# Local attention's values in halves of the TensorE array, its row sums in quarters, and two expert half-steps more at four places of a loop

## The chip, the cores and the metric

The kernel runs on one core of a Trainium2 chip. The metric is the device time of one execution in microseconds; before the change it is 1203.59 us (median of three runs, 1202.55 to 1213.24). All matmuls named below take fp32 operands unless said otherwise, and each such matmul stands in the trace as two records (two passes over its columns), so "x16" there is eight instructions.

## The reference, cut to what matters

The program is a small four-stage network over 8 sequences of 256 tokens, 128 wide: softmax cross attention with 16 heads of 8, a local transformer of two layers (8 heads of 64), a causal linear attention, and a mixture of 32 experts with 8 chosen per token. The change touches the local transformer's attention and the place of the experts' work. Local attention is, per layer and head, with windows of 64 keys looking at the window before:

```
sim  = einsum('bhwid,bhwjd->bhwij', 8 * q, k)      # masked to i-64 <= j <= i
attn = softmax(sim, axis=-1)
out  = einsum('bhwij,bhwjd->bhwid', attn, v)       # 64 values per head
```

The experts are `silu(x Wg + bg) * (x Wu + bu)`, times each token's weight for the expert, times `Wd`, summed over all 32 experts and one shared expert; the kernel takes them two at a time.

## The kernel before

**Turns.** The 8 sequences are taken in four turns of two (NB = 2). A turn has 512 tokens in four tiles of 128 (T = 4). Each of the five engines has its own program, written out by hand in the order in which it runs, and they meet by semaphores; there is no scheduler. What an engine does is in its source order, and an instruction that waits holds up all that stands behind it on its engine.

**Local attention.** Per layer there are 16 pairs (sequence, head); they are handled as eight groups g of two heads, four for each sequence. TensorE's order, for the four groups of one sequence, is a software pipeline (line 1057 on): `score_B(g)`, then `value_B(g - 1)`, then `back_B(g - 2)`.

- `score_B(g)` makes the transposed scores of the two heads, less each row's maximum, in two of three banks (lines 983, 988, 994). Line 994 runs its two heads in the two halves of the array's rows (64 each).
- ScalarE takes the exponential of each head's 320 columns into `PT` (line 1454).
- `value_B(g)` (lines 1008, 1009) multiplies by the values. The 65th column of `lv` is 1, so the 65th row of the output is the softmax's sum. The head's output is 65 partitions by 256 queries; one head after the other.
- ScalarE copies the 65 x 512 result out of PSUM (`raw_B`, line 1422), TensorE transposes it back in four pieces of 65 x 128 (`back_B`, line 1022), and VectorE divides (`quotient_B`, line 1861 a reciprocal, line 1863 a product).

VectorE's order in the same stage is written out: `rotated(m)` puts the rotary embedding on eight tiles (q and k of four token tiles), `scaled(m)` norms them, `maxima` takes the row maxima, and the quotients stand between these. `rotated(7)` ends with a bound on the sums of squares (line 1836), for which ScalarE's `inverse(3)` waits (lines 1381, 1384); that one stands in ScalarE's order between the exponentials of group 2 and of group 3. After the first sequence's groups TensorE transposes q and k of the second (`turned(4)` to `turned(7)`, line 948), and after the second's it goes on to the first chunk of the feed-forward layer (`hidden`, line 1081) and to `o_turned` (line 1031), which waits for all quotients of the second sequence.

**Experts.** A turn's experts are done inside the next turn's first attention. An expert pair n is two half-steps, k = 2n (gate matmul, line 1187; tanh on ScalarE, line 1522; product with the token weights on VectorE, line 2041) and k = 2n + 1 (up matmul, line 1194, and the down matmul of the pair before, line 1200; lines 2049 and 2055 on VectorE). There are 35 half-steps. The attention loop has 17 rounds s (`score_A(s)`, line 796, and `value_A(s - 1)`, line 811); in round s, `experts(9 + s)` does all half-steps below 9 + s, so one per round, and what is left comes in a tail behind the loop (10 half-steps). The fourth turn's own experts come at the very end and have no attention beside them. `value_A` has four heads at a time in four groups of 32 columns of the array. The SyncE queue loads the token weights, each when a buffer is free, and then writes and reads the attention's result through DRAM.

Of the kernel before, what the change touches and what calls it, by code (L numbers as in the profile page):

```python
# [15 lines left out]
ALU = mybir.AluOpType  # L16
ACT = mybir.ActivationFunctionType
# [6 lines left out]
TPB = N // 128  # L24
# [79 lines left out]
def flamingo(nc, a, out):  # L104

    with ExitStack() as ctx:
# [106 lines left out]
        lv = sb("lv", [128, T, LH, LD + 1])  # L213
# [37 lines left out]
        gel, hid = (part(4608 + 1536 * n, 1536).rearrange("p (c n) -> p c n", c=len(HCH)) for n in range(2))  # L251
        lkT = part(0, 2048, arena2).rearrange("p (c n) -> p c n", c=4)
# [119 lines left out]
        s_l_reciprocal = sem("s_l_reciprocal", 16)  # L372
# [262 lines left out]
        def _(pe):  # L635
# [12 lines left out]
            def pair_turn(i):  # L648
# [184 lines left out]
                def attention(before):  # L833
# [92 lines left out]
                def local(before):  # L926

                    pe.wait_ge(s_local_weights, 16 * len(local_loads))
                    for l in range(LAYERS):
# [69 lines left out]
                        def value_B(g):  # L999
# [261 lines left out]
        def _(act):  # L1261
# [6 lines left out]
            def pair_turn(i):  # L1268
# [62 lines left out]
                def attention(before):  # L1331
# [13 lines left out]
                    for n in range(2 * PAIRS_A):  # L1345
# [5 lines left out]
                        if n % 2:  # L1351
                            experts(9 + n // 2)
# [12 lines left out]
                    experts(9 + PAIRS_A)  # L1365
# [9 lines left out]
                def local():  # L1375

                    for l in range(LAYERS):
# [9 lines left out]
                        def projected(t):  # L1387
                            for part in range(3):
# [3 lines left out]
                                if part == 2:  # L1392
                                    A(lv[:, t, :, 0:LD], src[:, :].rearrange("p (h d) -> p h d", h=LH), ACT.Copy)\
# [717 lines left out]
```

## Time and profile before

| what | us |
|---|---|
| median of three runs | 1203.59 |
| the profiled execution | 1203.48 |
| its span | 1201.5 |
| TensorE matmul busy | 1043.4 (87%) |
| VectorE busy | 745.6 (62%) |
| ScalarE busy | 541.1 (45%) |
| GpSimd busy | 233.0 (19%) |

The span is what the profile covers from the first to the last instruction. A busy TensorE here is one that has a matmul under way by the modelled ends, so the share is high even where it is not at its peak. The granted TensorE clock is 0.979 of full speed over the run. Times within the span are counted from its start. The profile's timeline rows give the start, the length and, in brackets, how long the engine was idle before and for whom.

### The profile page before, as it was taken

How to read it: one execution, taken by the hardware profiler on the slowest of the kernel's cores; microseconds unless marked ns; L12 is line 12 of the kernel's file. 1: busy time of each engine (PE TensorE's matmuls, PEld its weight loads, DVE VectorE, ACT ScalarE, POOL GpSimd, SP SyncE). 2: the span in 40 equal slices, each digit the busy share in tenths (PEclk: the TensorE clock that was granted, in tenths of full speed). 3: DMA queues.
4: the chain of work that ended last, by engine and by line, in shares of the span. 5: the costliest groups of instructions: out<-in, count | busy, mean ns of one | idle time of the engine just before them, and what ended most of it. 6: DMA issues, size and time to landing. Idle time of an engine off the chain costs nothing.

```text
span 1201.5 us, 17644 instructions
## 1 busy us (share of the span) xinstructions
PE 1043.4 (87%) x6700; PEld 610.0 (51%) x6700; DVE 745.6 (62%) x1556; ACT 541.1 (45%) x1059; POOL 233.0 (19%) x250
## 2 busy tenths in 40 slices
PE   5988888988998898888899889888889888889898
PEld 4445646653443564655343466565434356456433
DVE  6647375387855738448775755736785674763567
ACT  4364454534544355444353447443535334535222
POOL 1314032220003205032000412303100140322200
PEclk9899999999999999999999999999999999999879
DMA  8220000001121000000212000000111200000022
GB/s 240 50 37 1 1 1 1 1 1 56 47 59 30 1 2 1 1 1 3 68 49 44 27 1 1 2 1 0 38 46 55 35 1 1 1 1 1 1 90 62
DMA packets 60868, 31.72 MB, mean 26 GB/s; under 512 B 38189, under 2 KB 51184, under 8 KB 60784
## 3 DMA queue, kind: packets, MB, share of 16 engines
q1 hardware_dynamic: 59684, 30.42, 9.5%
q8 instruction: 54, 0.88, 0.3%
q14 instruction: 30, 0.25, 0.1%
q10 hardware_dynamic: 972, 0.16, 0.1%
q0 software_dynamic: 128, 0.01, 0.0%
HBM read 28.02 MB, written 2.36 MB: 25 GB/s over the span
## 4 chain that ended last, share of the span: by engine, by line
PE 64%; DVE 21%; ACT 11%; issue 4%; DMA 0%; SPq 0%; DVEq 0%; ACTq 0%
PE bank L1194 5%; PE bank L1187 4%; PE bank L1008 4%; PE bank L896 4%; PE bank L1081 4%; PE bank L1200 4%; PE bank L994 3%; PE bank L811 3%; PE bank L968 3%; PE bank L1039 3%; DVE mx L1848 2%; PE bank L1009 2%; PE bank L710 2%; PE bank L660 2%; PE bank L796 2%
## 5 line engine op out<-in xcount | busy, mean ns | idle before, releaser
L593 POOL TENSOR_TENSOR arena<-arena,rot 128x256 f32<-128x256 f32 x64 | 53.2, 832 | 561.3 <-ACT arena L1397 561.3
L1706 DVE TENSOR_REDUCE mx<-bank 128x2 f32<-128x512 f32 x128 | 81.7, 683 | 29.0 <-PE bank L768 28.5
L1349 ACT ACTIVATE PT<-bank 128x512 f32<-128x512 f32 x128 | 69.5, 595 | 65.7 <-PE bank L796 65.6
L896 PE MATMUL bank<-w_qkv,hT 128*128 128x512 f32 x192 | 88.7, 601 | 7.7 <-DVE hT L1734 5.1
L1522 ACT ACTIVATE arena<-bank,vhalf 128x512 f32<-128x512 f32 (+1 forms) x68 | 46.8, 688 | 104.5 <-PE bank L1187 104.5
L710 PE MATMUL bank<-cf 128*128 128x512 f32 x176 | 88.6, 609 | 0.0
L2041 DVE SCALAR_TENSOR_TENSOR arena<-bank,vcol,wb 128x512 f32<-128x512 f32 x64 | 48.0, 749 | 65.4 <-ACT arena L1522 54.3
L1454 ACT ACTIVATE PT<-bank 128x320 f32<-128x320 f32 x128 | 48.8, 433 | 64.9 <-PE bank L994 64.9
L1194 PE MATMUL bank<-nT,w_u 128*128 128x512 f32 x128 | 73.4, 657 | 1.9 <-DVE arena L2055 1.9
L1848 DVE TENSOR_REDUCE mx<-bank 128x2 f32<-128x384 f32 (+1 forms) x96 | 53.2, 597 | 33.7 <-PE bank L968 33.7
L1861 DVE RECIPROCAL rsum<-bank 128x4 f32<-128x4 f32 x64 | 11.5, 180 | 99.3 <-PE bank L1022 98.5
L1397 ACT ACTIVATE arena<-bank 128x512 f32<-128x512 f32 x64 | 37.8, 591 | 76.1 <-PE bank L896 76.0
L1187 PE MATMUL bank<-nT,w_g 128*128 128x512 f32 x128 | 71.7, 642 | 0.0
L1008 PE MATMUL bank<-PT,lv 128*65 128x192 f32 x256 | 65.5, 338 | 5.5 <-ACT PT L1454 5.5
L1667 DVE TENSOR_TENSOR arena<-arena,qk_in 128x512 f32<-128x512 f32 x64 | 49.8, 818 | 22.8 <-ACT qk_in L1384 22.8
L1200 PE MATMUL bank<-arena,w_d 128*128 128x512 f32 x120 | 61.5, 594 | 0.0
L896 PEld LDWEIGHTS bank<-w_qkv,hT 128*128 128x128 f32 x192 | 34.9, 190 | 52.0 <-issue 47.4
L607 POOL TENSOR_TENSOR arena<-kv_c 128x1024 f32<-128x1024 f32 x16 | 31.4, 1995 | 150.4 <-DVE hT L1734 150.4
L595 POOL TENSOR_TENSOR arena<-arena,rot 128x256 f32<-128x256 f32 x64 | 57.2, 894 | 0.0
L1081 PE MATMUL bank<-nT,w 128*128 128x256 f32 (+1 forms) x192 | 48.1, 387 | 6.9 <-DVE nT L1624 6.9
L2055 DVE SCALAR_TENSOR_TENSOR arena<-bank,vcol,arena 128x512 f32<-128x512 f32 (+1 forms) x68 | 51.0, 751 | 2.4
L1422 ACT ACTIVATE oraw<-bank 65x512 f32<-65x512 f32 x64 | 37.9, 592 | 28.1 <-PE bank L1009 28.1
(238 smaller groups left out, 2194.9 us busy)
## 6 DMA issues: line engine op xcount, KB each, us to landing
wb<-w_dram SPq DMA_DIRECT2D x128, 128.0 KB, 2.9
w_qkv<-in_L_ffn_wqkv SPq DMA_DIRECT2D x2, 768.0 KB
x_tok<-in_x SPq DMA_DIRECT2D x4, 256.0 KB, 3.0
c_tok<-in_ctx SPq DMA_DIRECT2D x4, 256.0 KB, 3.3
order_dram<-att SPq DMA_DIRECT2D x16, 64.0 KB, 4.1
x_tok<-order_dram SPq DMA_DIRECT2D x8, 128.0 KB, 2.1
out<-o_out SPq DMA_DIRECT2D x4, 256.0 KB, 2.3
w<-in_L_ffn_w SPq DMA_DIRECT2D x2, 341.0 KB
```

The costliest lines, as they stand in the source:

```text
L593: nc.gpsimd.tensor_tensor(qk_s[:, m, :, 0:h2], qk[:, m, :, h2:LD], tab[:, :, 0:h2].to_broadcast([128, LH, h2]), ALU.mult)
L595: nc.gpsimd.tensor_tensor(qk_s[:, m, :, h2:LD], qk[:, m, :, 0:h2], tab[:, :, h2:LD].to_broadcast([128, LH, h2]), ALU.mult)\
L710: mm(bank[to][:, :], mean, cf[:, 0:512], start=True, stop=True)
L896: mm(bank[proj[n % 6]][:, :], hT[:, :, :].rearrange("p b n -> p (b n)")[:, 128 * t:128 * t + 128], w_qkv[:, l, INNER * part:INNER * part + ...
L1008: mm(o[:, 0:192], lv[:, TPB * bb, h, :], P[:, 0:192], start=True, stop=True)
L1081: last = mm(bank[ffb[b][c]][0:w, N * half:N * half + N], w_1[:, l, at:at + w], nT[:, cols(b)], start=True, stop=True)
L1187: mm(bank[gates[n % len(gates)]][0:m, :], w, nT[:, :], start=True, stop=True).then_inc(s_e_gate, 1)
L1194: mm(bank[ups[n % len(ups)]][0:m, :], w, nT[:, :], start=True, stop=True).then_inc(s_e_up, 1)
L1200: mm(bank[0][:, :], w_d[:, n - 2, :], hm[:, (n - 1) % 2, :], start=False, stop=False).then_inc(s_e_down, 1)
L1349: A(PT[:, n % 4, :, :].rearrange("p a b -> p (a b)"), bank[5 + n % 2][:, :], ACT.Exp, scale=float(DH) ** -0.5).then_inc(s_a_exp, 1)
L1706: V.tensor_reduce(mx[:, t, 8 * e + 2 * pp:8 * e + 2 * pp + 2], bank[3 + e][:, :].rearrange("p (a k) -> p a k", a=2), AX_X, ALU.max).then_i ...
L1848: V.tensor_reduce(mx[:, TPB * bb + t, h0:min(h0 + 2 * per, H):2], bank[mring[n % 4]][:, 0:w * per].rearrange("p (h k) -> p h k", h=per), A ...
```

## The change

It has four parts. (1) `value_B(g)` puts the two heads' values (now 64 columns of `lv` each, no column of ones) into partitions 0 to 63 and 64 to 127 of one bank, so that the two heads stand in two halves of the array's columns. (2) For every second group (g odd), the sums of the last four heads are made by a product with 32 columns of ones, in four groups of 32 columns, into the other half of that bank. The exponentials of eight heads are kept, in place of four (`probs`). (3) `raw_B` copies 128 x 256 for g even and 128 x 512 for g odd; `back_B` transposes two or four pieces of 128 x 128; the quotients of two groups are taken together (`quotients_B`), each one reciprocal and two products, and in VectorE's order the first stands behind `rotated(7)` and `scaled(4)`, `scaled(5)`, no longer ahead of `rotated(7)`. (4) `experts(9 + s)` becomes `experts(9 + s + s // 4)` on all engines: rounds 4, 8, 12 and 16 have two half-steps, and the tail 6 instead of 10.

```diff
+        def reached(s):
+            return 9 + s + s // 4
...
-        lv = sb("lv", [128, T, LH, LD + 1])
+        lv = sb("lv", [128, T, LH, LD])
...
+        def probs(n):
+            n = n % 8
+            return PT[:, n, :, :].rearrange("p a b -> p (a b)")[:, 0:320] if n < 4 else part(320 * (n - 4), 320)
...
-                        experts(9 + s)
+                        experts(reached(s))
...
-                            for e in range(2):
-                                o, h = bank[g % 2][0:LD + 1, N * e:N * e + N], 2 * p + e
-                                P = PT[:, (2 * g + e) % 4, :, :].rearrange("p a b -> p (a b)")
-
-                                mm(o[:, 0:192], lv[:, TPB * bb, h, :], P[:, 0:192], start=True, stop=True)
-                                last = mm(o[:, 128:256], lv[:, TPB * bb + 1, h, :], P[:, 192:320],
-                                          start=False, stop=True, skip_group_check=True)
+                            o = bank[g % 2]
+                            for kt in range(2):
+                                w, q0 = 192 - 64 * kt, 128 * kt
+                                for e in range(2):
+                                    last = mm(o[64 * e:64 * e + 64, q0:q0 + w], lv[:, TPB * bb + kt, 2 * p + e, :],
+                                              probs(2 * g + e)[:, 192 * kt:192 * kt + w], start=kt == 0, stop=True,
+                                              skip_group_check=True)
+                            if g % 2:
+                                for kt in range(2):
+                                    w, q0 = 192 - 64 * kt, 256 + 128 * kt
+                                    for n in range(4):
+                                        last = mm(o[32 * n:32 * n + 32, q0:q0 + w], ones[:, 0:32],
+                                                  probs(2 * g - 2 + n)[:, 192 * kt:192 * kt + w], start=kt == 0, stop=True,
+                                                  skip_group_check=True)
                             last.then_inc(s_l_values, 1)
...
-                            for t in range(TPB):
-                                for e in range(2):
-                                    k = 2 * t + e
-                                    last = tr(bank[2 + g % 2][:, (LD + 1) * k:(LD + 1) * k + LD + 1],
-                                              oraw[0:LD + 1, g % 2, N * e + 128 * t:N * e + 128 * t + 128],
-                                              ident[0:LD + 1, 0:LD + 1])
+                            for at in range(0, 512 if g % 2 else 256, 128):
+                                last = tr(bank[2 + g % 2][:, at:at + 128], oraw[:, g % 2, at:at + 128], ident)
...
-                            A(oraw[0:LD + 1, g % 2, :], bank[g % 2][0:LD + 1, :], ACT.Copy).then_inc(s_l_values_out, 1)
+                            w = 512 if g % 2 else 256
+                            A(oraw[:, g % 2, 0:w], bank[g % 2][:, 0:w], ACT.Copy).then_inc(s_l_values_out, 1)
...
-                                if n >= 4:
-                                    act.wait_ge(s_l_values, of(s_l_values, base // 2 + (n - 4) // 2 + 1))
+                                if n >= 8:
+                                    act.wait_ge(s_l_values, of(s_l_values, base // 2 + 2 * (n // 4) - 2))
...
-                        def quotient_B(g):
...
+                        def quotients_B(g):
...
+                            sums = bank[3][:, 256:512].rearrange("p (t n x) -> p t n x", t=TPB, n=4)
+                            r = rsum[:, TPB * bb:TPB * bb + TPB, 2 * p:2 * p + 4]
+                            V.reciprocal(r.unsqueeze(3), sums[:, :, :, 0:1]).then_inc(s_l_reciprocal, 1)
...
+                            for e in range(2):
+                                src = bank[2 + e][:, 0:256].rearrange("p (t h d) -> p t h d", t=TPB, h=2)
+                                V.tensor_tensor(o_tok[:, TPB * bb:TPB * bb + TPB, 2 * (p + e):2 * (p + e) + 2, :], src,
...
-                        quotient_B(0)
                         rotated(7)
                         scaled(4, l)
                         scaled(5, l)
-                        quotient_B(1)
+                        quotients_B(0)
                         scaled(6, l)
                         scaled(7, l)
-                        quotient_B(2)
-                        quotient_B(3)
+                        quotients_B(2)
```

TensorE, local attention, groups 1 and 0 of a sequence: the values of group 1 and the transposes of group 0. Names: `PT` holds exponentials, `lv` the values, `cf` the constants (the ones, the identity), `oraw` the copied result; the last numbers are the output's partitions (or the stationary operand's columns) and columns. Before:

```order
L1008 MATMUL bank<-PT,lv 65x192
L1009 MATMUL bank<-PT,lv 65x128
L1008 MATMUL bank<-PT,lv 65x192
L1009 MATMUL bank<-PT,lv 65x128
L1022 MATMUL bank<-cf,oraw 128x65 x4
```

and now:

```order
L1017 MATMUL bank<-PT,lv 64x192 x2
L1017 MATMUL bank<-PT,lv 64x128 x2
L1024 MATMUL bank<-PT,cf 32x192 x4
L1024 MATMUL bank<-PT,cf 32x128 x4
L1036 MATMUL bank<-cf,oraw 128x128 x2
```

Four matmuls of the pair stand in two halves; eight more, in four quarters, follow for the sums, and two transposes of 128 stand where four of 65 were. For group 2 (even) the eight are not there.

VectorE, the same stage, from the end of `rotated(6)` on. Names: `qk_ss` are sums of squares, `rsum` the reciprocals, `arena` holds q, k and the result. Before:

```order
L1840 TENSOR_TENSOR arena<-arena 128x512
L1861 RECIPROCAL rsum<-bank 128x2x2
L1863 TENSOR_TENSOR arena<-bank,rsum 128x2x128
L1827 TENSOR_TENSOR arena<-arena,rot 128x512
L1832 TENSOR_REDUCE qk_ss<-qk_sq 128x8
L1836 TENSOR_SCALAR qk_ss<-qk_ss 128x16
L1840 TENSOR_TENSOR arena<-arena 128x512
L1667 TENSOR_TENSOR arena<-arena,qk_in 128x512 x2
```

and now:

```order
L1852 TENSOR_TENSOR arena<-arena 128x512
L1839 TENSOR_TENSOR arena<-arena,rot 128x512
L1844 TENSOR_REDUCE qk_ss<-qk_sq 128x8
L1848 TENSOR_SCALAR qk_ss<-qk_ss 128x16
L1852 TENSOR_TENSOR arena<-arena 128x512
L1679 TENSOR_TENSOR arena<-arena,qk_in 128x512 x2
L1873 RECIPROCAL rsum<-bank 128x2x4
L1877 TENSOR_TENSOR arena<-bank,rsum 128x2x128 x2
```

The quotient, which waits for TensorE's transposes, has moved behind `rotated(7)` (four rows) and the scaling of two tiles.

TensorE, round 4 of the first attention's loop in the second turn. Before:

```order
L796 MATMUL bank<-lq,arena 128x128 x8
L1187 MATMUL bank<-nT,w_g 128x512
L768 MATMUL bank<-arena,lq 128x256 x4
L811 MATMUL bank<-PT,arena 32x128 x8
L670 MATMUL bank<-cb,mx_p 128x128
```

and now:

```order
L805 MATMUL bank<-lq,arena 128x128 x8
L1199 MATMUL bank<-nT,w_g 128x512
L1206 MATMUL bank<-nT,w_u 128x512
L1212 MATMUL bank<-arena,w_d 128x512
L777 MATMUL bank<-arena,lq 128x256 x4
L820 MATMUL bank<-PT,arena 32x128 x8
L679 MATMUL bank<-cb,mx_p 128x128
```

The up and down matmuls of the same expert pair now follow its gate at once; they stood in the next round.

## Rows read from the trace of the kernel before

**Rows 1.** Page, part 4: the chain that ended last, shares by engine.

```profile
PE 64%; DVE 21%; ACT 11%; issue 4%; DMA 0%; SPq 0%; DVEq 0%; ACTq 0%
```

**Rows 2.** Timeline of TensorE, first sequence's groups, layer 0, second turn.

```profile
402.12 0.54 PE L1008 MATMUL bank<-PT,lv 128*65 128x192 f32 x2
...
403.26 0.43 PE L983 MATMUL bank<-cb 128*128 128x320 bf16 x2
...
404.47 0.54 PE L1008 MATMUL bank<-PT,lv 128*65 128x192 f32 x2
...
405.61 0.41 PE L1022 MATMUL bank<-cf,oraw 65*128 65x65 f32 x4
...
408.21 0.41 PE L1022 MATMUL bank<-cf,oraw 65*128 65x65 f32 x4
409.31 0.54 PE L1008 MATMUL bank<-PT,lv 128*65 128x192 f32 x2 [0.68 <-ACT PT L1454]
...
410.44 1.04 PE L948 MATMUL bank<-cf,arena 128*128 128x128 f32 x8
411.32 0.66 PE L1022 MATMUL bank<-cf,oraw 65*128 65x65 f32 x8
411.81 1.04 PE L948 MATMUL bank<-cf,arena 128*128 128x128 f32 x8
```

**Rows 3.** Timeline of ScalarE, the same stretch.

```profile
404.58 0.77 ACT L1454 ACTIVATE PT<-bank 128x320 f32<-128x320 f32 x2 [0.52 <-PE bank L994]
...
408.14 0.22 ACT L1381 ACTIVATE qk_lg<-qk_ss 128x16 f32<-128x16 f32 x1 [1.74 <-DVE qk_ss L1836]
...
408.51 0.74 ACT L1454 ACTIVATE PT<-bank 128x320 f32<-128x320 f32 x2
```

**Rows 4.** Timeline of VectorE, the same stretch.

```profile
402.34 0.68 DVE L1840 TENSOR_TENSOR arena<-arena 128x512 f32<-128x512 f32 x1
406.06 0.18 DVE L1861 RECIPROCAL rsum<-bank 128x4 f32<-128x4 f32 x1 [3.05 <-PE bank L1022]
...
407.93 0.17 DVE L1836 TENSOR_SCALAR qk_ss<-qk_ss 128x16 f32<-128x16 f32 x1
...
410.37 1.28 DVE L1667 TENSOR_TENSOR arena<-arena,qk_in 128x512 f32<-128x512 f32 x2
```

**Rows 5.** Windows, L811 alone: stretch, length, matmul busy (records under way), loads, clock.

```profile
334.48:334.54 0.06, 0.05 (x4) 0.05 (x8) 1.00 0.36 137
...
334.48:334.89 0.41, 0.40 (x16) 0.38 (x16) 1.00 0.68 195
```

**Rows 6.** Windows, L994 alone, the scores of one pair.

```profile
403.77:403.82 0.05, 0.04 (x2) 0.05 (x2) 1.00 0.00 0
...
403.77:404.29 0.52, 0.51 (x8) 0.52 (x8) 1.00 0.12 32
```

**Rows 7.** Timeline of TensorE, end of the second sequence's groups.

```profile
434.08 0.41 PE L1022 MATMUL bank<-cf,oraw 65*128 65x65 f32 x4
434.93 0.46 PE L1022 MATMUL bank<-cf,oraw 65*128 65x65 f32 x4 [0.44 <-ACT oraw L1422]
...
436.58 1.04 PE L1031 MATMUL bank<-cf,arena 128*128 128x128 f32 x8
```

**Rows 8.** Timeline of VectorE, the same place: the last quotient.

```profile
435.64 0.42 DVE L1863 TENSOR_TENSOR arena<-bank,rsum 128x256 f32<-128x256 f32 x1
```

**Rows 9.** Timeline of TensorE, the experts' tail behind the attention loop, second turn.

```profile
349.08 1.02 PE L1187 MATMUL bank<-nT,w_g 128*128 128x512 f32 x2
349.93 1.02 PE L1194 MATMUL bank<-nT,w_u 128*128 128x512 f32 x2
350.79 1.02 PE L1200 MATMUL bank<-arena,w_d 128*128 128x512 f32 x2
...
355.05 1.02 PE L1187 MATMUL bank<-nT,w_g 128*128 128x512 f32 x2
```

**Rows 10.** Windows, rounds 4 to 7: PE, PEld, DVE, ACT, POOL, clock, DMA.

```profile
312.51:324.15 11.64, 11.13 (x129) 4.96 (x126) 9.48 (x18) 6.33 (x12) 0.00 (x0) 1.00 0.13 45
```

More of the change, by code:

```diff
@@ L371, in flamingo @@
         s_l_values_turned = sem("s_l_values_turned", 16)
-        s_l_reciprocal = sem("s_l_reciprocal", 16)
+        s_l_reciprocal = sem("s_l_reciprocal", 8)
         s_l_normalised = sem("s_l_normalised", 16)
@@ L1351, in attention @@
                         if n % 2:
-                            experts(9 + n // 2)
+                            experts(reached(n // 2))
                         if n in (9, 17, 25):
@@ L1364, in attention @@
                             A(kf_exp[:, :], kf_min[:, :], ACT.Exp).then_inc(s_c_k_exp, 1)
-                    experts(9 + PAIRS_A)
+                    experts(reached(PAIRS_A))
                     act.wait_ge(s_a_values, of(s_a_values, PAIRS_A))
@@ L1392, in projected @@
                                 if part == 2:
-                                    A(lv[:, t, :, 0:LD], src[:, :].rearrange("p (h d) -> p h d", h=LH), ACT.Copy)\
+                                    A(lv[:, t, :, :], src[:, :].rearrange("p (h d) -> p h d", h=LH), ACT.Copy)\
                                         .then_inc(s_l_projection_out, 1)
@@ L1571, in _ @@
             V.memset(mx_p[:, :, :, :, :], 0.0)
-            V.memset(hT[:, :, :], 0.0)
-            V.memset(lv[:, :, :, LD:LD + 1], 1.0).then_inc(s_setup, 1)
+            V.memset(hT[:, :, :], 0.0).then_inc(s_setup, 1)
             dve.wait_ge(s_setup_turned, 1)
@@ L1776, in attention @@
                     for s in range(PAIRS_A + 1):
-                        experts(9 + s)
+                        experts(reached(s))
                         if s < PAIRS_A - 8:
@@ L1853, in maxima @@
                             max_split(T + NB * l + bb, slice(TPB * bb, TPB * bb + TPB))
-                        def quotient_B(g):
+                        def quotients_B(g):
                             k = l * NB * LH // 2 + g
                             bb, p = g // (LH // 2), g % (LH // 2)
-                            dve.wait_ge(s_l_values_turned, of(s_l_values_turned, k + 1))
-                            src = bank[2 + g % 2][:, 0:4 * (LD + 1)].rearrange("p (t e x) -> p t e x", t=TPB, e=2)
-                            r = rsum[:, TPB * bb:TPB * bb + TPB, 2 * p:2 * p + 2]
-                            V.reciprocal(r.unsqueeze(3), src[:, :, :, LD:LD + 1]).then_inc(s_l_reciprocal, 1)
-                            dve.wait_ge(s_l_reciprocal, of(s_l_reciprocal, k + 1))
-                            V.tensor_tensor(o_tok[:, TPB * bb:TPB * bb + TPB, 2 * p:2 * p + 2, :], src[:, :, :, 0:LD],
-                                            r.unsqueeze(3).to_broadcast([128, TPB, 2, LD]), ALU.mult).then_inc(s_l_normalised, 1)
+                            dve.wait_ge(s_l_values_turned, of(s_l_values_turned, k + 2))
+                            sums = bank[3][:, 256:512].rearrange("p (t n x) -> p t n x", t=TPB, n=4)
+                            r = rsum[:, TPB * bb:TPB * bb + TPB, 2 * p:2 * p + 4]
+                            V.reciprocal(r.unsqueeze(3), sums[:, :, :, 0:1]).then_inc(s_l_reciprocal, 1)
+                            dve.wait_ge(s_l_reciprocal, of(s_l_reciprocal, k // 2 + 1))
+                            for e in range(2):
+                                src = bank[2 + e][:, 0:256].rearrange("p (t h d) -> p t h d", t=TPB, h=2)
+                                V.tensor_tensor(o_tok[:, TPB * bb:TPB * bb + TPB, 2 * (p + e):2 * (p + e) + 2, :], src,
+                                                r[:, :, 2 * e:2 * e + 2].unsqueeze(3).to_broadcast([128, TPB, 2, LD]),
+                                                ALU.mult).then_inc(s_l_normalised, 1)
                         rotated(0)
@@ L1905, in local @@
                         output_added(0)
-                        quotient_B(4)
-                        quotient_B(5)
-                        quotient_B(6)
+                        quotients_B(4)
                         normal_B(0)
-                        quotient_B(7)
+                        quotients_B(6)
                         def times_gelu(b, c):
```

2 lines of the change are left out of this document (1 added, 1 removed).

## The prediction, made before the changed kernel was run

> **What bounds the kernel now.** I read the page's chain of waits first: TensorE carries 64% of it, VectorE 21%, ScalarE 11%, and transfers nothing [rows 1]. So a microsecond of TensorE's stream is a microsecond of the run where that stream has no gaps, and the timeline of each engine at the changed places shows which gaps there are. Then I read the windows of single lines, for what a matmul costs in a part of the array.
>
> In the first sequence's groups TensorE runs without a gap from 402.12 to 408.46 (the four transposes at 408.21 take 0.25, see below), and then stands for 0.85 us until 409.31, ahead of the values of group 3 [rows 2]. The trace names the exponential. That one began at 408.51, behind a small logarithm at 408.14 which had waited 1.74 us for VectorE's line 1836 [rows 3]. Line 1836 ran at 407.93, because VectorE had stood 3.05 us at the reciprocal of group 0, from 403.02 to 406.06, and `rotated(7)` was queued behind it [rows 4]. So the gap is one of order on VectorE. In the second sequence's groups nothing of the kind is there; its end has a gap ahead of the last transposes (434.93), which wait for ScalarE's copy [rows 7].
>
> **The change, part by part.** All times are lengths from one start to the next on TensorE.
>
> *Values.* A pair took 1.14 us (402.12 to 403.26) [rows 2]. A 128-column pass takes 0.109 us: the eight fp32 transposes of line 948 take 0.88, from 410.44 to 411.32 [rows 2]. A head's share is two passes of 192 and two of 128 columns, 640 columns, 0.545 us; two heads, one after the other, are 1.09, and 0.05 is the entry. In halves the two would run side by side. No row has column halves. Two neighbours bound it. Line 811 has column quarters: 4 records are under way within 0.06 us and 16 have begun 0.35 us later [rows 5], so they go in four rounds of four, 0.117 apart, and all end after 0.48 us, where the columns alone are 0.436: 0.04 more. Line 994 has row halves in just this shape (192 and 128): 2 records under way by 403.82, the eighth by 404.29 [rows 6], so the last ends about 404.40, and the values start at 404.47 [rows 2]: 0.07 to 0.08 to leave a divided array. An even pair is then 0.545 + 0.04 + 0.08 = **0.67 us**, 0.47 less. By line 994 alone (403.78 to 404.47) it is 0.69. The floor is 0.545; the ceiling is 1.21, if the halves take turns (1.09 + 0.12).
>
> *Sums.* Eight matmuls in quarters, two rounds of 192 and two of 128 columns in each pass: again 0.545 + 0.04 + 0.08 = 0.67. An odd pair is **1.34 us**, 0.20 more than 1.14; floor 1.09.
>
> Here a rule bears on it. Leaving row halves costs 0.07 to 0.08 us [rows 2, 6]. The Trainium skill, TensorEngine Tiling (Array Packing), Key Properties, has it that changing the tiling mode, not just the tile, drains the engine; by this rule the step from halves to quarters pays too, as I have counted it. If it paid nothing, the 32 odd pairs would give back 32 x 0.08 = 2.6 us more. So far as these rows go, the trace agrees with the rule.
>
> *Transposes.* Eight of 65 columns take 0.49 us (411.32 to 411.81), a group's four 0.25 [rows 2]. Now an even group has two of 128, 0.22, an odd one four, 0.44.
>
> *First sequence, from values 0 to the end of `turned(7)`.* Before: 402.12 to 411.81 + 0.87 = 412.68, 10.56 us. Scores take 1.21 (403.26 to 404.47) [rows 2]. After: 0.67 + 1.21 + 1.34 + 0.22 + 1.21 + 0.67 + 0.44 + 1.34 + 0.88 + 0.66 + 0.87 = 9.51, if TensorE waits nowhere. A pair's exponentials end 2.09 us after its scores start (404.58 + 0.77 against 403.26) [rows 2, 3]; group 3's scores, values 2 and transposes 1 are 2.32, so values 3 needn't wait. The next scores need only the first of the two exponentials, 1.7 us after the start of the scores before, and scores with even values are 1.88. `rotated(7)` now starts at 403.02 and took 1.5 us to its line 1836; even at twice that it is there at 406, when ScalarE comes to it behind the copy of group 1. `scaled(6)` and `scaled(7)` stand behind the joined quotients: transposes 1 end at 407.9, about 1.2 us of quotients and 1.28 of scaling [rows 4] end at 410.4; TensorE comes to `turned(6)` at 410.7. Gain **1.05 us**, 0.85 of it the gap.
>
> *Second sequence.* The same pieces without a gap: to the end of values 7, -0.47 + 0.20 - 0.03 - 0.47 + 0.19 + 0.20 = -0.38, so they end at 433.70. The last transposes stood 0.85 us behind that point (434.08 to 434.93) [rows 7], since the copy of 512 columns lies between, and it still does: 434.55, and 0.44 long. Then the joined quotients: 0.2 until VectorE sees them, 0.22 for the reciprocal, 0.34 and 0.42 for the products [rows 4, 8], near 436.25. `o_turned` needs both; it started at 436.58 and was not waiting for the one quotient of before (435.64 + 0.42) [rows 7, 8]. Gain **0.30 us**: most of what TensorE saves is given back here.
>
> Two layers, four turns: 8 x 1.35 = **10.8 us**. ScalarE's shorter copies, the memset left out, the eight buffers for exponentials and VectorE's fewer reciprocals cost or give nothing: none of them is what TensorE waits for, save the last copy, whose size stays.
>
> *Experts.* Two expert pairs leave each tail of three turns. In the tail two pairs take 355.05 - 349.08 = 5.97 us [rows 9], with the chain of tanh and three VectorE products as the bound. Put behind another half-step in the loop they cost TensorE's time alone, 0.85 + 0.86 + 0.86 each, 5.14 for two. That gives 0.83 us. In rounds 4 to 7 VectorE is busy 9.48 of 11.64 us [rows 10], with maxima that release the next scores; another pair's products, some 2.2 us, go in with 2.57 us more of room (11.7 of 14.2), but closely, so I take 0.2 off: 0.6 a turn, **1.9 us** in all. Bounds: 2.5, and nothing or a loss of 2. SyncE's transfer of the attention's result starts later by the longer loop, but it stands behind token weights that now come earlier, and it has room.
>
> The sum is 12.7 us against the profiled execution, 1203.48 us (span 1201.5, and 2 around it; the median of the runs is 0.1 higher): **1190.8 us**.
>
> **The rivals.**
>
> *Dividing the array costs more than 0.12.* Each change of division might pay for loads that could not be made ahead, or a longer drain: x more for an even pair, 2x for an odd one, 96x in all. With x = 0.06, a second such exit, it is 5.8 us: **1196.6 us**. For it: no row has column halves or a step from halves to quarters. Against: line 811 enters and leaves quarters at the small price above. At x = 0.13 nothing is left of the gain.
>
> *It costs less.* No drain between halves and quarters: **1188 us**; at the floors of 0.545 and 1.09, 11.8 us less than forecast, near 1179.
>
> *The order on VectorE frees nothing.* If the exponentials of group 3 come as late as before, because `rotated(7)` beside GpSimd's squares is slow or ScalarE's copy of the longer group 1 stands ahead, the 0.85 us stays: 8 x 0.85 = 6.8, **1197.6 us**. Against: VectorE was idle for 3.05 us just there.
>
> *The loop doesn't take the half-steps.* If VectorE's maxima come late in rounds 5 to 8, a turn loses 1 us instead of 0.2 and more: **1194 us**.
>
> *The other side: the halves take turns.* That is the case in which the change doesn't do what it says: two heads that read two different moving tensors in column halves are served one after the other. Each of 64 pairs is then 0.54 us dearer than forecast (1.21 against 0.67), 34.6 us: **1225 us**. It decides from x = 0.26 on, where the run is 1% slower. Against: quarters with four different moving tensors do run side by side [rows 5].
>
> **How the numbers follow.** About 12 us, 1%, is what a measurement can tell from no change. Chances: forecast 0.45, dearer division 0.18, cheaper 0.12, gap stays 0.10, loop 0.08, halves take turns 0.07. The forecast lies 0.8 us to the fast side of the 1% mark (1191.6), and its own spread is about 3 us, so of its 0.45 a little over half is faster; with the cheaper case that is 0.40 for faster, 0.53 for within 1%, 0.07 for slower. The range runs from 1184, halfway to the floors, to 1200, which holds the dear division up to x = 0.09 and the gap that stays; outside are the last case and the ends of the second and third.
>
> **What would show it.** Line 1017 with 8 records: even pairs 0.67 us from start to the next line, odd pairs with line 1024 1.34. No gap ahead of values 3 in the first sequence, and line 1848 ahead of the first reciprocal. A gap of some 0.3 us ahead of `o_turned`, for the joined quotients. In the tail two gates fewer, and in rounds 4, 8, 12 and 16 no wait of TensorE for VectorE's maxima over 0.2 us. Wrong would be: pairs over 0.8 us, or odd pairs over 1.6.

## The result, and the profile after

The changed kernel takes 1201.52 us (median of 20 runs, 1192.28 to 1204.04), the kernel before 1206.84 (median of 20 runs beside it, 1199.96 to 1213.24). Compared round by round the ratio is **0.9934, 95% interval 0.9910 to 0.9959**: some 8 us less, between 4.9 and 10.9. (The runs of each kernel spread over some 12 us, so that their medians, 5.3 apart, say less than their means, 8.2 apart.) That is faster, but by less than the 1% that was called distinguishable. The forecast, 1190.8 us in 1184 to 1200, was 10.7 us too low, and the range missed the time by 1.5 us. The kernel before measured 3.25 us more here than the 1203.59 that the forecast started from; against that base the forecast was a ratio of 0.9894.

The profiled execution took 1194.86 us. Its page, of the changed kernel (busy time of each engine; the granted clock in 40 slices; the chain that ended last):

```profile
span 1193.1 us, 18475 instructions
PE 1040.0 (87%) x7148; PEld 591.2 (50%) x7148; DVE 750.0 (63%) x1523; ACT 534.7 (45%) x1059; POOL 232.8 (20%) x250
PEclk9899999998999999999999999999999999999989
PE 64%; DVE 20%; ACT 11%; issue 3%; DMA 1%; ACTq 1%; DVEq 0%; SPq 0%
```

The shares of the chain are what they were, to one percent of the span [rows 1]. So where the time went can't be read from the page; it has to be read between the same points of both traces. I took the starts of TensorE's first matmul of each stage, in every turn and layer, and looked at how the distance between neighbours changed. Wherever the clock was the same in both, each turn and each layer show the same numbers to 0.01 or 0.02 us:

| stretch on TensorE | change, us | times |
|---|---|---|
| scores of group 0 to `turned(4)` | -0.88 | 8 |
| `turned(4)` to the scores of group 4 | +0.21 | 8 |
| scores of group 4 to `o_turned` | -0.06 | 8 |
| `o_turned` to the next stage | +0.06 | 8 |
| first attention, rounds 0 to 8 | +0.86 | 3 |
| rounds 8 to the end of the loop | +4.29 | 3 |
| the tail behind the loop | -5.97 | 3 |
| all other stages | 0.00 | |

So local attention gave 8 x 0.67 = 5.4 us, and the experts 3 x 0.82 = 2.5. Together 7.85, which is the timed ratio (0.9934 of 1203.48 is 7.9 less). The spans differ by 8.4; the other 0.55 is the remainder of larger steps of both signs (+2.35 up to the first turn's layers, +1.5 and +1.7 ahead of the attention loops of the second and fourth turn, -0.9 behind the second turn's tail, -5.2 from the last layers to the end), and these lie only where one of the traces has TensorE at 1.2 GHz and the other at 2.4. The same row of the page before was

```profile
PEclk9899999999999999999999999999999999999879
```

with a mean of 0.979 against 0.986 after.

**First sequence.** Timeline of TensorE in the changed kernel, layer 0 of the second turn (start, length, then line, operation and tile; in brackets the idle time before it and its releaser):

```profile
402.89 0.76 PE L1017 MATMUL bank<-PT,lv 128*64 128x192 f32 x8
403.59 0.45 PE L992 MATMUL bank<-cb 128*128 128x320 bf16 x2
404.81 0.77 PE L1017 MATMUL bank<-PT,lv 128*64 128x192 f32 x8
405.50 0.75 PE L1024 MATMUL bank<-PT,cf 128*32 128x192 f32 x16
406.19 0.44 PE L1036 MATMUL bank<-cf,oraw 128*128 128x128 f32 x2
406.46 0.43 PE L992 MATMUL bank<-cb 128*128 128x320 bf16 x2
407.67 0.76 PE L1017 MATMUL bank<-arena,lv 128*64 128x192 f32 x8
408.37 0.66 PE L1036 MATMUL bank<-cf,oraw 128*128 128x128 f32 x4
408.95 0.76 PE L1017 MATMUL bank<-arena,lv 128*64 128x192 f32 x8
409.65 0.75 PE L1024 MATMUL bank<-arena,cf 128*32 128x192 f32 x16
410.33 1.09 PE L957 MATMUL bank<-cf,arena 128*128 128x128 f32 x8
411.26 0.82 PE L1036 MATMUL bank<-cf,oraw 128*128 128x128 f32 x6
411.91 1.04 PE L957 MATMUL bank<-cf,arena 128*128 128x128 f32 x8
```

No row has a bracket: the 0.85 us ahead of the values of group 3 [rows 2] is gone, and TensorE runs from 402.89 on without a wait. The halves do run side by side: an even pair is 0.70 us from start to start (402.89 to 403.59), where it was 1.14, an odd one 1.38 (404.81 to 406.19). But the transposes, which the change does not divide, became dearer than their columns: those of group 1, four of 128, take 0.58 (408.37 to 408.95), where 0.44 is four times 0.109, and the eight of line 957 take 0.93 (410.33 to 411.26) in place of 0.88 [rows 2]. By the single starts of the four, the second follows 0.165 after the first, the next two 0.109 each, and the values 0.203 after the last: 0.055 more on the way in and 0.09 more on the way out.

VectorE (first row) and ScalarE in the same stretch:

```profile
405.86 0.17 DVE L1848 TENSOR_SCALAR qk_ss<-qk_ss 128x16 f32<-128x16 f32 x1
```

```profile
406.32 0.60 ACT L1435 ACTIVATE oraw<-bank 128x512 f32<-128x512 f32 x1 [0.64 <-PE bank L1024]
406.81 0.21 ACT L1393 ACTIVATE qk_lg<-qk_ss 128x16 f32<-128x16 f32 x1
407.77 0.77 ACT L1467 ACTIVATE arena<-bank 128x320 f32<-128x320 f32 x2 [0.50 <-PE bank L1003]
```

VectorE's bound (line 1848) is now there at 405.86, before ScalarE comes to the logarithm, and ScalarE no longer waits for it. The exponentials of group 3 wait for their own scores alone; they waited behind a logarithm that was itself 1.74 us late [rows 3].

**Second sequence.** TensorE and VectorE at its end:

```profile
433.41 0.75 PE L1024 MATMUL bank<-arena,cf 128*32 128x192 f32 x16
434.09 0.44 PE L1036 MATMUL bank<-cf,oraw 128*128 128x128 f32 x2
434.88 0.66 PE L1036 MATMUL bank<-cf,oraw 128*128 128x128 f32 x4 [0.35 <-ACT oraw L1435]
435.37 1.03 PE L1093 MATMUL bank<-nT,w 128*128 128x256 f32 x4
436.62 1.09 PE L1043 MATMUL bank<-cf,arena 128*128 128x128 f32 x8 [0.23 <-DVE arena L1877]
```

```profile
435.57 0.21 DVE L1873 RECIPROCAL rsum<-bank 128x8 f32<-128x8 f32 x1 [1.46 <-PE bank L1036]
435.81 0.76 DVE L1877 TENSOR_TENSOR arena<-bank,rsum 128x256 f32<-128x256 f32 x2
```

At 434.09 TensorE is where it was at 434.08 [rows 7], in a trace in which this sequence began 0.10 later: of the 0.38 us that the products were to save, 0.09 came. Then the copy, the last transposes and the joined quotients follow, and `o_turned` waits 0.23 for the latter. It starts 0.06 earlier than before, and the stage after it no earlier at all: behind the wait the second transpose of `o_turned` starts 0.165 after the first, where all the others are 0.109 apart, and before, without a wait there, the first was too.

**Experts.** The end of the loop in the same turn, round 16 with its two half-steps:

```profile
340.48 1.12 PE L1199 MATMUL bank<-nT,w_g 128*128 128x512 f32 x2
341.44 1.02 PE L1206 MATMUL bank<-nT,w_u 128*128 128x512 f32 x2
342.30 1.02 PE L1212 MATMUL bank<-arena,w_d 128*128 128x512 f32 x2
343.25 0.64 PE L820 MATMUL bank<-PT,arena 128*32 128x128 f32 x16
```

The up and down matmuls follow their gate with no wait and cost their own 0.86 and 0.95 us. The loop is 0.86 + 4.29 = 5.15 us longer, the tail 5.97 shorter [rows 9].

### The profile page after: what moved, and what is told of

It is laid out like the page before. It is cut to its first block, busy times and chain, and to the rows that moved or that the text cites. A ratio compares the mean times of both kernels' runs of the same rounds, so it can differ in the third digit from the quotient of the medians.

```text
span 1193.1 us, 18475 instructions
## 1 busy us (share of the span) xinstructions
PE 1040.0 (87%) x7148; PEld 591.2 (50%) x7148; DVE 750.0 (63%) x1523; ACT 534.7 (45%) x1059; POOL 232.8 (20%) x250
## 4 chain that ended last, share of the span: by engine, by line
PE 64%; DVE 20%; ACT 11%; issue 3%; DMA 1%; ACTq 1%; DVEq 0%; SPq 0%
PE bank L1199 5%; PE bank L1206 5%; PE bank L905 4%; PE bank L1212 4%; PE bank L1017 4%; PE bank L1003 3%; PE bank L1093 3%; PE bank L977 3%; PE bank L1051 3%; PE bank L820 2%; DVE mx L1860 2%; PE bank L1036 2%; DVE mx L1718 2%; PE bank L669 2%; PE bank L992 2%
## 5 line engine op out<-in xcount | busy, mean ns | idle before, releaser
L1873 DVE RECIPROCAL rsum<-bank 128x8 f32<-128x8 f32 x32 | 6.6, 207 | 95.0 <-PE bank L1036 95.0
L1003 PE MATMUL bank<-lq,arena 64*128 64x192 f32 (+1 forms) x512 | 49.0, 310 | 0.0
L777 PE MATMUL bank<-arena,lq 64*128 64x256 bf16 x256 | 35.3, 276 | 14.7 <-DVE mx L1718 9.6
L977 PE MATMUL bank<-arena,lq 64*128 64x192 f32 (+1 forms) x512 | 48.1, 317 | 0.0
```

The lines of the kernel that those rows point to most:

```text
L977: last = mm(o[e][:, w * j:w * j + w], lq[r, p0 + j, q0:q0 + 128], lkT[r, p0 + j, q0 - WIN * t:q0 + 128], start=False, stop=j == per - 1, s ...
L1003: last = mm(o[e][:, 192 * kt:192 * kt + w], lkT[r, p, k0:k0 + 128], lq[r, p, k0:k0 + w], start=False, stop=kt == 1, skip_group_check=True)
```

## The experiments

Each kernel is the one before or the changed one with the edit shown. "Structural" change means the sum of the steps between landmarks, as in the table above; it is told against the kernel before.

**One part alone: the loop.** The kernel before with two half-steps in rounds 4, 8, 12 and 16.

```diff
+        def reached(s):
+            return 9 + s + s // 4
...
-                        experts(9 + s)
+                        experts(reached(s))
```

> The kernel before with the experts' half-steps moved alone (rounds 4, 8, 12, 16 take two). First theory, that the parts of the change add up as the landmarks of the two traces show: from the first scores of a turn's loop to the transposes behind it 4.29 + 0.86 us more, in the tail 5.97 less, 0.82 us less in each of three turns, 2.5 us less than before in all. Rival, that the half-steps gain only because local attention was changed beside them: no difference at these landmarks, 0 us.

Measured: 1201.4 us (10 runs), ratio 0.9957 (0.9924 to 0.9991). The steps are +0.86, +4.29 and -5.97 in each of three turns, -0.82 together, and 0.00 in all of local attention. The parts add up: what the loop gives in the changed kernel it gives alone.

**The other part alone: local attention.** The changed kernel with one half-step a round.

```diff
-            return 9 + s + s // 4
+            return 9 + s
```

> The changed kernel with one half-step per round again, so the local attention's change alone. First theory: 0.67 us less per layer and turn (0.88 less up to the fifth transposes, 0.21 given back behind them, nothing in the second sequence), 5.4 us less than before in all. Rival, that the interplay with the experts matters: less than 4 us.

Measured: 1199.83 us (10 runs), ratio 0.9945 (0.9914 to 0.9977). Steps -0.88, +0.21, -0.05, +0.06, eight times: -5.4 us, half of the 10.8 of the forecast.

**The order on VectorE without the products.** The kernel before, the array undivided in its values, with only the first quotient moved.

```diff
                         rotated(6)
-                        quotient_B(0)
                         rotated(7)
                         scaled(4, l)
                         scaled(5, l)
+                        quotient_B(0)
                         quotient_B(1)
```

> The kernel before with VectorE's first quotient moved behind rotated(7) and the scaling of two tiles, and nothing else: no array division is changed. First theory, that the gain of local attention is the gap of 0.85 us ahead of the values of group 3: the gap goes, and the value pairs stay 1.14 us, so 0.8 to 0.85 us less per layer and turn, 6.4 to 6.8 us less than before, more than the whole change of local attention gave (5.4). Rival, that shorter value pairs let the gap close: the gap stays at 0.5 us or more and the run is within 2.5 us of before.

Measured: 1201.46 us (12 runs), ratio 0.9948 (0.9920 to 0.9975). Timeline of TensorE in this kernel, at the values of group 3, where the kernel before waited [rows 2]:

```profile
412.82 0.41 PE L1022 MATMUL bank<-cf,oraw 65*128 65x65 f32 x4
413.07 0.49 PE L1008 MATMUL bank<-PT,lv 128*65 128x192 f32 x2
413.39 0.38 PE L1009 MATMUL bank<-PT,lv 128*65 128x128 f32 x2
...
414.16 1.04 PE L948 MATMUL bank<-cf,arena 128*128 128x128 f32 x8
```

The values start 0.25 us after the transposes of group 1, which is the length of these: the wait is gone. The step to `turned(4)` is -0.89 and nothing is given back behind it: 8 x 0.89 = 7.1 us. **This one moved line is worth more than the whole of the change to local attention** (5.4): the halves, the quarters, the wider transposes and the joined quotients together cost 0.22 us a layer and turn, 1.8 us in all. The timed ratios of this kernel and of the one before it, 0.9948 and 0.9945, do not tell 1.7 us apart; the traces do.

**Order and loop together, without the products.** Both edits above on the kernel before.

> The kernel before with that move of the quotient and the experts' half-steps, without the array's division. First theory: 6.4 to 6.8 and 2.5 us, 9 us less than before, about 1.2 us less than the changed kernel. Rival, that the division is worth something beside them: the changed kernel stays ahead by 2 us or more.

Measured: 1195.31 us (11 runs), ratio 0.9909 (0.9877 to 0.9941), structural -9.6 (8 x 0.89 and 3 x 0.82), 1.7 less than the changed kernel, where 1.2 had been expected. Run again beside another kernel:

> The kernel before with the quotient moved and the half-steps at 9 + s + s // 4, again, on the chip and beside the runs of the kernel with s // 2. Both theories: 9.6 us less than before by the landmarks, ratio 0.992.

1198.33 us (11 runs; the kernel before 1204.93 there), ratio 0.9921 (0.9888 to 0.9954), the same steps.

**The order undone in the changed kernel.** The joined quotients ahead of `rotated(7)`.

```diff
                         rotated(6)
+                        quotients_B(0)
                         rotated(7)
                         scaled(4, l)
                         scaled(5, l)
-                        quotients_B(0)
```

> The changed kernel with the first joined quotients ahead of rotated(7) again, all the rest of the change in place. First theory, that the gap ahead of the values of group 3 is VectorE's order: the joined quotients wait for the transposes of group 1, so rotated(7) ends some 5.5 us later than in the changed kernel, and the values of group 3 start about 3.5 to 4 us later; 8 times that is about 30 us more than the changed kernel. Rival, that the divided array removed the gap: within 5 us of the changed kernel.

Measured, one execution: 1246.68 us beside 1203.6 for the kernel before. VectorE and ScalarE in this kernel:

```profile
426.60 0.21 DVE L1873 RECIPROCAL rsum<-bank 128x8 f32<-128x8 f32 x1 [5.37 <-PE bank L1036]
```

```profile
429.03 0.21 ACT L1393 ACTIVATE qk_lg<-qk_ss 128x16 f32<-128x16 f32 x1 [4.58 <-DVE qk_ss L1848]
```

and TensorE, from the values of group 3 on:

```profile
430.20 1.34 PE L1017 MATMUL bank<-arena,lv 128*64 128x192 f32 x8 [3.64 <-ACT arena L1467]
431.46 1.30 PE L1024 MATMUL bank<-arena,cf 128*32 128x192 f32 x16
```

The joined quotient waits 5.37 us, for the transposes of group 1 and not of group 0, with `rotated(7)` behind it, and ScalarE waits 4.58 for the bound. The wait ahead of the values of group 3 is 3.64 us in all eight places, within the 3.5 to 4 expected; eight of them are 29 us, the 30 expected. But the distances between the landmarks grow by more, against the changed kernel: by 4.1 to 4.8 us up to `turned(4)` and by 0.2 to 1.9 behind it, 5.1 to 6.7 a layer and turn and 47 us in all. The rest goes with the clock: in each of the eight places the granted clock fell to 1.2 GHz within 1 us of the end of the wait, and the same values and sums took 1.26 and 1.23 us (430.20 to 432.69) in place of 0.69 and 0.68. In the changed kernel, without the wait, the clock is at 2.4 GHz in all these places. The move of the quotient is thus what makes joined quotients possible, as well as what takes the gap away.

**What a change of division costs.** The changed kernel with its filler matmuls ahead of the projections of a turn's second sequence (they compute nothing that is used) replaced by blocks of the shapes in dispute. A full block is four matmuls of 128 columns, a block of halves is line 1017's, one of quarters line 1024's.

```diff
+                    full(); full(); halves(); halves(); full(); quarters(); quarters(); full()
+                    halves(); quarters(); full(); halves(); full(); full()
```

(written on one line here; each is a call of its own).

> The changed kernel with four idle-time matmuls in each turn replaced by a sequence of fp32 blocks, none of which is used: full (four of 128x128), halves (192 and 128 columns in two column halves), quarters (the same in four), in the order full, full, halves, halves, full, quarters, quarters, full, halves, quarters, full, halves, full, full. Theory of the prediction, leaving a divided array costs 0.08 us once: full after full 0.44 us from start to start, halves before halves 0.59, halves before full 0.67, full before halves 0.44. Theory from the trace of the changed kernel, every change of division costs, also from full to halves: full before halves 0.50 to 0.58, halves before quarters 0.67 to 0.70, halves before halves 0.55 to 0.60.

Measured, one execution: 1233.17 us, longer by what the blocks add; only the distances inside the sequence are of use. TensorE in the second turn (line 723 is the full block, 729 halves, 736 quarters; x16 or x32 are two blocks of one kind in a row):

```profile
394.28 1.95 PE L723 MATMUL bank<-cf 128*128 128x128 f32 x16
396.16 1.31 PE L729 MATMUL bank<-cf 128*64 128x192 f32 x16
397.40 1.16 PE L723 MATMUL bank<-cf 128*128 128x128 f32 x8
398.49 1.29 PE L736 MATMUL bank<-cf 128*32 128x192 f32 x32
399.71 1.16 PE L723 MATMUL bank<-cf 128*128 128x128 f32 x8
400.80 0.76 PE L729 MATMUL bank<-cf 128*64 128x192 f32 x8
401.49 0.75 PE L736 MATMUL bank<-cf 128*32 128x192 f32 x16
402.17 1.16 PE L723 MATMUL bank<-cf 128*128 128x128 f32 x8
403.26 0.76 PE L729 MATMUL bank<-cf 128*64 128x192 f32 x8
403.96 2.05 PE L723 MATMUL bank<-cf 128*128 128x128 f32 x16
```

A full block between two divided ones takes 1.09 us (397.40 to 398.49). Full after full and before full takes 0.89, by the single starts inside the first row. So it pays 0.20: 0.10 on the way in, where its first pass takes 0.21 instead of 0.11, and 0.10 on the way out. A block of halves with halves before it and full behind it takes 0.64, one with full before it and halves behind it 0.595, and its columns alone are 0.545 (640 of them by 0.109 for 128): 0.05 in, 0.10 out. Quarters are 0.57 and 0.66. Halves before quarters take 0.69 (400.80 to 401.49), as much as before full: that change pays like any other. The first, second and fourth turn agree to 0.01 us, the first turn's first row apart, which is partly at 1.2 GHz; of the third the trace lacks the end. **Each change of division costs about 0.10 us for leaving one and 0.03 to 0.10 for entering the next, whichever they are**; blocks of one division in a row pay nothing. The transposes above pay less on entering the full array, 0.055, and as much on leaving it. What I had expected of a full block was half of its real size, since an fp32 matmul here is two passes and a transpose one; the test is in the differences, and these fit the dear division.

**Do the halves depend on the order in which they are issued?** The changed kernel with the values head by head, as they were written before, not pass by pass.

```diff
-                            for kt in range(2):
-                                w, q0 = 192 - 64 * kt, 128 * kt
-                                for e in range(2):
+                            for e in range(2):
+                                for kt in range(2):
+                                    w, q0 = 192 - 64 * kt, 128 * kt
```

> The changed kernel with the four matmuls of a pair's values in the order head 0 first key tile, head 0 second, head 1 first, head 1 second, where the change alternates the heads. Theory that a column half takes its matmuls from the queue whatever stands between: even pairs stay 0.70 us from the first to what follows. Rival, that the queue is taken in order and a matmul of the same half holds up the other half's behind it: the second head starts only with the last pass of the first, 0.43 us later, and an even pair is about 1.1 us, an odd one 1.8.

Measured, one execution: 1195.34 us. An even pair on TensorE in this kernel:

```profile
400.13 0.77 PE L1017 MATMUL bank<-PT,lv 128*64 128x192 f32 x8
400.83 0.45 PE L992 MATMUL bank<-cb 128*128 128x320 bf16 x2
```

0.70 us, as with the heads alternating. By the single starts the two heads' first passes of 192 columns begin 0.013 us apart (0.007 before), and the first head's matmul of 128 columns, which the program issues ahead of the second head, 0.38 after the first start. In strict order, with the second head behind the first head's two matmuls, it would have been 1.1, and the odd pair 1.8 (it is 1.38). That rival fell. The records do not name the head or the order in the queue; that both heads run at once is read from the length, since 1.09 is what their columns take in turn.

**More half-steps in the loop.** Order and loop without the products, with two half-steps in every second round, not every fourth.

```diff
-            return 9 + s + s // 4
+            return 9 + s + s // 2
```

> The kernel before with the quotient moved and the experts at 9 + s + s // 2: eight half-steps more in the loop, two left in the tail. Theory that a moved expert pair costs TensorE's time alone in the loop: another 4 half-steps are again 0.82 us less per turn or a little more, 1.6 to 1.7 per turn against the kernel before, so 7.1 + 5.0, 12 us less than before and 2.5 us less than with s // 4. Rival, VectorE becomes the bound in rounds 0 to 7, where it also takes the maxima: it was busy 9.48 of 11.64 us in rounds 4 to 7 with two expert pairs, and with three would need some 11.7 of 14.2; a stall of TensorE for the maxima shows there, and the gain over s // 4 is under 1 us or negative.

Measured: 1196.33 us (6 runs), ratio 0.9900 (0.9852 to 0.9948), with 1198.33 beside it for every fourth round. The steps are +3.9, +6.87 and -12.23, so -1.45 a turn in place of -0.82; 1.6 to 1.7 had been expected. The loop grew by 10.77 us, where eight more half-steps are 10.28 of TensorE's time (four times 2.57). The rival shows in part: in two rounds with one half-step, TensorE's line 772 takes 0.70 us, not 0.33,

```profile
313.14 0.77 PE L772 MATMUL bank<-arena,lq 64*128 64x256 bf16 x4
313.84 0.65 PE L815 MATMUL bank<-PT,arena 128*32 128x128 f32 x16
```

while it waits for VectorE's maxima (line 1710). It costs about 0.5 us a turn, and the gain over every fourth round is 1.9 us, not under 1. Structural change -7.1 - 4.4 = **-11.5 us**, the most of all kernels. All the intervals of the table below lie under 1. The timed runs do not separate this kernel from the changed one; the traces put it 3.6 us ahead of the changed kernel.

| kernel | structural, us | ratio (95%) |
|---|---|---|
| loop alone | -2.5 | 0.9957 (0.9924 to 0.9991) |
| local attention alone | -5.4 | 0.9945 (0.9914 to 0.9977) |
| order alone | -7.1 | 0.9948 (0.9920 to 0.9975) |
| the change | -7.85 | 0.9934 (0.9910 to 0.9959) |
| order and loop | -9.6 | 0.9909, 0.9921 |
| order and longer loop | -11.5 | 0.9900 (0.9852 to 0.9948) |

## Why the prediction missed

**The gap on VectorE: right.** The 0.85 us ahead of the values of group 3 went, for the reason given (the reciprocal stood ahead of `rotated(7)`), and the kernel with that move alone shows it by itself, at 0.89.

**The pairs: a little low.** 0.67 was forecast for an even pair and 0.70 came, 1.34 for an odd one and 1.38 came. The forecast had 0.08 for leaving a division [rows 2, 6]; the single starts of the kernel before give 0.09 (404.272 to 404.473, less a pass of 0.109). The halves run side by side, the rival in which they take turns is out.

**The price of dividing the array: the step that failed.** The working charged 0.12 once for every divided block, and let the blocks between them cost their columns alone. The probe shows a price at every change, 0.10 out and up to 0.10 in, paid by undivided blocks too. The transposes are where it fell: those of group 1 stand between values and values of a divided array and pay on both sides, 0.58 for 0.44; those of group 0 0.27 for 0.22; `turned(4)` and `turned(5)` 0.93 for 0.88. In the first sequence, up to `turned(4)`, the forecast was 7.10 us from values 0, and 7.44 came (402.89 to 410.33). Of these 0.34, 0.14 are the four pairs and 0.19 the transposes. So the gain of the sequence was 0.67, not 1.05. This is the rival "dividing the array costs more", which had 0.18 and 1196.6 us; the profiled execution before less the structural change is 1195.6. That they agree so well is in part luck: the rival put the price on the pairs, 0.06 on an even one and 0.12 on an odd one, where 0.03 and 0.04 came, and had nothing for the transposes, where more of it fell. Behind the total lies a plainer point. By the rows of this trace the products save 0.88 us a sequence in the even pairs, and cost 0.48 in the odd ones and 0.51 in the transposes (1.50 for 0.99), and 0.05 at line 957. What is left is a loss. The rows for a pair's gain were in the profile before; the count of changes was not made. Beside those inside the scores, which both kernels have, there were three in a sequence before (the values behind the scores' row halves, in groups 0 to 2), and there are ten after (into the values and out of them in each group, and from halves to quarters in the two odd ones).

The price itself stood in the trace of the kernel before, at the place where the working called it small. Line 811 was read for entering quarters, but not for leaving them. It takes 0.58 from start to start (334.49 to 335.07), where its columns are 0.436 and the working's 0.04 + 0.08 would make it 0.56. And an undivided matmul between two divided ones paid there too:

```profile
335.40 1.13 PE L1187 MATMUL bank<-nT,w_g 128*128 128x512 f32 x2
336.46 0.65 PE L811 MATMUL bank<-PT,arena 128*32 128x128 f32 x16
```

That is 1.06 us for the matmul that takes 0.85 in the tail, with undivided ones on both sides [rows 9].

Here the Trainium skill, TensorEngine Tiling (Array Packing), Key Properties, was cited for the drain when the tiling mode changes. The step from halves to quarters does pay, 0.69 in the probe, so rule and trace agree; but I had applied it to divided blocks alone, and a change back to the full array is a change of mode as well.

**The second sequence: 0.30 forecast, nothing came.** The mechanism was the one described: values, the copy, the transposes, then the joined quotients, for which `o_turned` waits 0.23. But the values ended 0.09 earlier and not 0.38, again by the price of division: 0.14 at the pairs, some 0.10 at the transposes and 0.04 at an undivided matmul of the layer norm that stands ahead of the values of group 3. What stands behind the values was sized rightly within 0.06 a piece (the last transposes 0.79 behind them for 0.85, the reciprocal 0.69 behind these for 0.64), so `o_turned` came 0.06 earlier and not 0.30, and lost that 0.06 itself, at its start behind the wait.

**The experts: right in kind, and 0.6 a turn became 0.82.** The loop grew by 5.15 us, as worked out (5.14), and the tail shrank by 5.97. The 0.2 that I took off for stalls on VectorE wasn't needed; 0.6 us over three turns.

**The base and the width of the range.** The structural terms explain 4.85 us of the 10.7 by which the time was missed (12.7 less 7.85); the base is 3.36 (1206.84 less 1203.48), and 2.5 stays open. With the price of division alone the time would have been 1195.6, inside the range; the base took it out. The forecast stood on one profiled execution and three runs. 20 runs of the same kernel have a median 3.25 us higher, and the changed kernel's profiled execution, 1194.86, is at the fast end of its own 20 runs. The three runs already spread over 10.7 us, and no part of the range was for that. With the measured base and the measured steps the sum is 1206.84 - 7.85 = 1199.0, still 2.5 below the changed kernel's median. With runs that spread over 12 us that says little: with means in place of medians, 1207.38 - 7.85 is 0.4 above the 1199.13 measured.

**The chances.** Within 1% was the likeliest of the three, and that is what the ratio shows; of the cases, it was the one at 0.18 and not the one at 0.45.

## What to carry to other kernels

Before dividing TensorE's array for one product, count the changes of division in the whole sequence of matmuls, the undivided neighbours' too, and set about 0.15 us for each against the columns saved: in a software pipeline of short stages the neighbours can pay more than the product gains. When an edit has several parts, look for the cheapest that removes a wait; here one moved instruction in VectorE's order was worth 7.1 us, and the rewritten products cost 1.8 of it. For gains under 1%, compare distances between the same points of two traces, which repeat to 0.01 or 0.02 us, and give the base of a forecast the spread of its runs.

## What the runs showed of the hardware

- A change between full array, column halves and column quarters cost 0.12 to 0.20 us in all in the probe, 0.09 to 0.10 for leaving and 0.03 (quarters), 0.05 (halves) or 0.10 (full, fp32 matmul) for entering. For fp32 transposes of 128 in the changed kernel entering the full array cost 0.055, and so did a start behind a wait of 0.23 us (`o_turned`).
- Two heads in column halves overlap even where all of the first head's matmuls are issued first (0.70 us for the pair, starts 0.013 us apart). The Trainium skill, TensorE: Matmul & The Clock Gate (Part 3, The mechanism), says that matmuls start and end in program order. If the queue holds them in the order of the kernel's text, which the trace does not show by itself, matmuls of a free half start here while those issued earlier for the other half are still waiting. On the starts, for work in column halves, the measurement decides; the order of the ends is modelled in the trace and not shown.
- The run-to-run spread of this one-core kernel goes with the granted clock. Over 34 timed executions of the kernel before (1198.45 to 1214.90 us, clock 0.986 to 0.969) the time rises by 0.38 us for each us that TensorE spends at 1.2 GHz rather than 2.4, over 16 others by 0.41, as fits through them. It depends on where they fall: in the two profiled executions, at 0.979 and 0.986, steps between -5.2 and +2.35 us nearly cancelled.
- In the kernel with the order undone the granted clock fell from 2.4 to 1.2 GHz at each of eight waits of 3.64 us, within 1 us of its end. The waits were 29 us and the longer distances 47. The waits of 0.85 us of the kernel before had no such fall: the clock is at 2.4 GHz from 3 us before to 3 us behind all eight.
